# The first weight tile ahead of x and the identity on SyncE's DMA queue

## The chip, the cores and the metric

The kernel runs on the 8 cores of one Trainium2 chip. Each core works on 2 of the 16 batches, and nothing passes between cores while it runs. The metric is the device time of the slowest core, in microseconds.

## The reference, cut to what matters

Four decoder layers act on a hidden state `x` of 16 x 64 tokens by 512 channels. Each layer adds a cross attention and a feed-forward part, both scaled by the tanh of a gate:

```
x = x + tanh(g_xattn[0]) * L0_xattn(layernorm(x), ctx, Wq, Wk, Wv, Wo)    # 32 heads of 128, 4 key/value heads
x = x + tanh(g_ffn[0])   * L0_ffn(layernorm(x), ...)                      # quantized SwiGLU
... three more layers: rotary attention and LoRA experts, attention and
    routed LoRA, Fourier autocorrelation and a SwiGLU of 1376
```

In layer 0 the keys and values are made of the context and the normalized latents together: `hidden = concat([context, layernorm(x)])`, `k = hidden @ Wk`, `v = hidden @ Wv`, `q = layernorm(x) @ Wq`. So the first product needs the first weight tile, the context and x.

## The kernel before, in words

A core holds its 128 tokens on the 128 partitions. All weights come in 65 tiles, which `plan` (L350) numbers by first use: tile 0 is Wv of layer 0, tile 1 the first quarter of layer 0's queries, tile 16 a part of layer 0's Wo, tile 20 the second half of layer 1's Wv, tile 23 the down projection of layer 0's feed-forward part. Most tiles are 128 x 2048 float32, 1 MB; tile 23 is half that.

A tile goes through three stations. SyncE issues its DMA from HBM into one of seven `raw` buffers (L552). ScalarE copies it into a `split` buffer as float32r, the high part (step `HI`, L1015). VectorE subtracts that from the raw tile, which gives the low part (step `LO`, L1209). TensorE then forms each product in three passes: high by high, high by low, low by high (L605, L623). Four `split` buffers stand against seven raw ones. SyncE waits before each tile from the eighth on for the `LO` of the tile seven earlier, whose buffer it takes.

SyncE's program (from L535) walks the tiles in order. Ahead of tile `i` it issues every entry of the list `INPUTS` whose last field is at most `i` and that has not been issued yet. All loads go onto one queue. x is 256 KB (2 KB on each of 128 partitions), the identity 64 KB, the context 256 KB, the gates 8 KB.

The order of the work on each engine is written out by hand. `START` reads:

```
LN:a0 LO TURN:a0 WARM:q1:8:9 hi TURN:ctx HI LO lo SPREAD:ctx LO WARM:q1:5:103 lo hi LO WARM:q1:7:102 hi LO HI VALUES:0:0 hi
```

Each engine runs its own part of these steps in this order and waits on semaphores where it needs another engine. TensorE's part is: `TURN:a0` transposes the normalized x (L655; four transposes, which need x, its layer norm and the identity); `WARM` multiplies the identity by itself 8 times into bank q1, with no use made of the product (L642; each shows as two MATMUL instructions); `TURN:ctx` transposes the context; 12 more warming products; then `VALUES:0:0` (L623, bank_s), `VALUES:0:1` and `QUERIES:0:0` (L605).

The layer norm ahead of `TURN:a0` is on VectorE, with the root on GpSimd (L1226 to L1233, L1628). ScalarE makes the high parts of the transposed latents, then the first half of tile 0's high part, then those of the context, then the second half of tile 0, then `SPREAD` (L1041), which puts the context's transposed high and low parts between the latents in `hid`. `VALUES:0:0` reads `hid`, so it waits for `SPREAD`. Its first eight products need only the high part of tile 0.

Later in layer 0, GpSimd's step `GAIN0` (L1601, L1605) multiplies tile 23 in its raw buffer by the feed-forward scale as soon as it has landed. Around it VectorE makes the low parts of tiles 17 to 20; `OUT:0` (L1203) ends the attention of layer 0.

Of the kernel before, what the change touches and what calls it, by code (L numbers as in the profile page):

```python
# [17 lines left out]
P = 128  # L18
B, S, D = 16, 64, 512
# [31 lines left out]
F32, F32R, BF16 = mybir.dt.float32, mybir.dt.float32r, mybir.dt.bfloat16  # L51
I32, U32 = mybir.dt.int32, mybir.dt.uint32
# [298 lines left out]
def plan():  # L351
# [28 lines left out]
    for step in main:  # L380
# [4 lines left out]
        else:  # L385
# [7 lines left out]

INPUTS = [("x", D, F32, 0), ("ident", P, F32, 0), ("ctx", D, F32, 1), ("gates", 16, F32, 1), ("pos", P, I32, 8),
          ("rope", POSITIONS // P * 2 * P, F32, 8), ("mask", BC * S, I32, 8), ("ffn0", 3 * D + 3 * I0, F32, 12),
          ("route1", KC * ROUTER + EXPERTS + P, F32, 26), ("bias2", D + 16, F32, 32), ("fourier", FOURIER * P, F32, 36)]

# [1 line left out]
def build(nc, dram, y):  # L401
# [21 lines left out]
    with ExitStack() as ctx:  # L423
# [3 lines left out]
        def sem(name):  # L427
            return ctx.enter_context(nc.semaphore(name))

        done = {e: sem(e + "_done") for e in ENGINES}  # L430
        pe_done, act_done, dve_done, pool_done = (done[e] for e in ENGINES)
        loaded = {name: sem("loaded_" + name) for name, *_ in INPUTS}
        tile_in = [sem("tile_in%d" % i) for i in range(RAW_SLOTS)]
# [101 lines left out]
        @block.sync  # L535
        def _(sp):
            waiting = list(INPUTS)
            offset = 0
            for i in range(len(tiles) + 1):
                while waiting and (waiting[0][3] <= i or i == len(tiles)):  # L540
                    name = waiting.pop(0)[0]
                    if name == "fourier":

                        sp.wait_ge(dve_done, at("dve", ("DOWN0",), "x"))
                    sp.dma_start(loads[name], dram[name]).then_inc(loaded[name], 16)
                if i == len(tiles):
                    break
                slot, cols = i % RAW_SLOTS, tiles[i][1]
                if i >= RAW_SLOTS:

                    sp.wait_ge(dve_done, at("dve", ("LO", i - RAW_SLOTS, 1), "lo"))
                sp.dma_start(raw[slot][:, 0:cols], dram["weights"][offset:offset + P * cols].rearrange("(p c) -> p c", p=P)  # L552
                             ).then_inc(tile_in[slot], 16)
                offset += P * cols
            sp.wait_ge(dve_done, at("dve", ("ADD3",), "x"))
            sp.dma_start(y, x[:, :]).then_inc(stored, 16)
            for e in ENGINES:
                sp.wait_ge(done[e], number[e])
            sp.wait_ge(stored, 16)
# [1211 lines left out]
```

## Time and profile before

| | us |
|---|---|
| median of 3 runs | 311.55 (311.26 to 311.59) |
| the profiled execution | 310.99 |
| its span, slowest core (core 5) | 309.2 |
| spans of the 8 cores | 306.3 to 309.2 |
| TensorE busy in the span | 288.4 |
| VectorE busy | 245.0 |
| ScalarE busy | 200.0 |
| DMA, over the span | 68.04 MB, mean 220 GB/s |

The profile is of one execution, on core 5. Its times run from the core's first instruction. A busy share is a mean over a stage; what a stage waits for is read from the timeline and from the chain of waits, which is followed back from the last instruction.

### The profile page before, as it was taken

The numbers are of one execution on the slowest core, as the hardware profiler recorded it, in microseconds if no ns is written. First come the engines' busy times: TensorE is split into PE (matmuls) and PEld (weight loads), VectorE is DVE, ScalarE is ACT, GpSimd is POOL, SyncE is SP. The second block draws the span as 40 slices with busy tenths as digits, with TensorE's granted clock in tenths as the row PEclk, the third lists the DMA queues.
The fourth block names the chain that finished last, engine by engine and source line by source line (L and its number), as shares of the span: only waits on it lengthen the run. The fifth ranks groups of instructions, "written<-read, shape, count | busy, mean of one in ns | idle before, by whom it ended". The sixth has DMA issues, their size and how long they took to land.

```text
span 309.2 us, 4535 instructions; the slowest of 8 cores (306.3 to 309.2 us)
## 1 busy us (share of the span) xinstructions
PE 288.4 (93%) x1586; PEld 243.2 (79%) x1586; DVE 245.0 (79%) x379; ACT 200.0 (65%) x382; POOL 59.5 (19%) x50
## 2 busy tenths in 40 slices
PE   1999999999999897999999999999998887799997
PEld 2889888888887685878888888789997655488886
DVE  2476899799689897999979598567377788798992
ACT  2577898898864754679876885134698951565650
POOL 0000023121432222258233400000023101100000
PEclk9999999999999997999999999799999999999999
DMA  5999999999999485689945959533653688302000
GB/s 169 320 322 337 331 335 336 331 338 342 306 328 301 140 260 184 219 259 272 309 141 220 290 141 298 206 122 138 191 169 137 213 252 268 136 2 102 0 3 34
DMA packets 11111, 68.04 MB, mean 220 GB/s; under 512 B 1360, under 2 KB 1744, under 8 KB 4048
## 3 DMA queue, kind: packets, MB, share of 16 engines
q1 hardware_dynamic: 11088, 67.74, 67.4%
q8 instruction: 13, 0.21, 0.3%
q14 instruction: 10, 0.08, 0.1%
HBM read 67.47 MB, written 0.26 MB: 219 GB/s over the span
## 4 chain that ended last, share of the span: by engine, by line
PE 77%; DVE 10%; ACT 4%; DMA 3%; issue 3%; POOL 2%; SPq 0%; POOLq 0%; ACTq 0%; DVEq 0%
PE bank_q L623 21%; PE bank_o L623 21%; PE bank_s L759 5%; PE bank_q L605 5%; PE bank_s L623 5%; PE bank_v L780 5%; DVE split L1209 3%; DMA ctx_sb<-in_ctx 3%; PE bank_t L738 3%; PE bank_p L768 3%; ACT split L1015 2%; PE bank_v L642 1%; POOL prob L1590 1%; DVE x_sb L1203 1%; ACT prob L1086 1%
## 5 line engine op out<-in xcount | busy, mean ns | idle before, releaser
L1209 DVE TENSOR_TENSOR split<-raw,split 128x1024 fp32r<-128x1024 f32 (+4 forms) x94 | 147.7, 1589 | 9.5 <-ACT split L1015 9.4
L1015 ACT ACTIVATE split<-raw 128x1024 fp32r<-128x1024 f32 (+5 forms) x99 | 121.0, 1250 | 14.2 <-DMA raw<-in_weights 6.9
L623 PE MATMUL bank_o<-split,OT 128*128 128x512 f32 (+1 forms) x240 | 60.7, 404 | 0.0
L623 PE MATMUL bank_q<-split,hid 128*128 128x512 f32 (+1 forms) x240 | 58.7, 393 | 0.0
L623 PEld LDWEIGHTS bank_o<-split,OT 128*128 128x128 f32 (+1 forms) x240 | 44.2, 189 | 9.8 <-DVE OT L1341 0.2
L623 PEld LDWEIGHTS bank_q<-split,hid 128*128 128x128 f32 x240 | 43.7, 188 | 8.2
L1590 POOL TENSOR_TENSOR prob<-prob,sinv 128x512 f32<-128x512 f32 (+1 forms) x20 | 25.4, 1270 | 111.0 <-DVE sinv L1334 111.0
L1086 ACT ACTIVATE prob<-bank_s,bias 128x128 f32<-128x128 f32 (+1 forms) x80 | 26.6, 347 | 9.3 <-DVE bias L1325 9.3
L1574 POOL TENSOR_TENSOR qn<-rotary 128x512 f32<-128x512 f32 x9 | 17.9, 1994 | 29.5 <-DVE rotary L1288 29.5
L780 PE MATMUL bank_v<-PT,V 128*128 128x256 f32 (+1 forms) x80 | 20.8, 382 | 0.8 <-ACT PT L1015 0.8
L759 PE MATMUL bank_s<-KT,QT 128*128 128x128 f32 (+2 forms) x160 | 20.6, 272 | 0.0
L759 PEld LDWEIGHTS bank_s<-KT,QT 128*128 128x128 f32 (+1 forms) x160 | 19.8, 191 | 0.7 <-issue 0.3
L605 PE MATMUL bank_q<-split,hid 128*128 128x512 f32 (+2 forms) x72 | 18.1, 402 | 2.2 <-DVE hid L1249 1.2
L605 PEld LDWEIGHTS bank_q<-split,hid 128*128 128x128 f32 x72 | 13.5, 204 | 6.1 <-ACT hid L1015 2.3
L1325 DVE TENSOR_REDUCE bias<-bank_s 128x4 f32<-128x512 f32 (+1 forms) x20 | 11.6, 578 | 7.9 <-PE bank_s L759 7.9
L1341 DVE TENSOR_TENSOR OT<-bank_v,OT 128x512 fp32r<-128x512 f32 (+1 forms) x20 | 13.7, 683 | 5.0 <-ACT OT L1015 4.8
L780 PEld LDWEIGHTS bank_v<-PT,V 128*128 128x128 f32 (+1 forms) x80 | 14.0, 184 | 3.3 <-ACT PT L1015 1.0
L1086 ACT ACTIVATION_READ_ACCUMULATOR prob<-bank_s,bias 128x1 f32 x80 | 16.5, 206 | 0.0
L1628 POOL TENSOR_TENSOR ln<-ln,lnp 128x1 f32<-128x1 f32 x8 | 4.4, 554 | 61.2 <-DVE ln L1229 61.2
L1015 ACT ACTIVATE OT<-bank_v 128x512 fp32r<-128x512 f32 (+1 forms) x20 | 12.0, 600 | 5.2 <-PE bank_v L780 5.2
L623 PE MATMUL bank_s<-split,hid 128*128 128x512 f32 (+2 forms) x72 | 15.1, 360 | 0.0
L1015 ACT ACTIVATE PT<-bank_p 128x512 f32<-128x512 f32 x20 | 12.1, 605 | 2.4 <-PE bank_p L768 2.3
(230 smaller groups left out, 381.7 us busy)
## 6 DMA issues: line engine op xcount, KB each, us to landing
raw<-in_weights SPq DMA_DIRECT2D x54, 1024.0 KB, 8.7
raw<-in_weights SPq DMA_DIRECT2D x7, 768.0 KB, 6.4
inv<-in_ffn SPq DMA_DIRECT2D x1, 1152.0 KB, 23.5
four<-in_fourier SPq DMA_DIRECT2D x1, 832.0 KB, 9.3
rope_sb<-in_rope SPq DMA_DIRECT2D x1, 512.0 KB, 19.6
raw<-in_weights SPq DMA_DIRECT2D x1, 512.0 KB, 11.6
raw<-in_weights SPq DMA_DIRECT2D x1, 384.0 KB, 9.2
route_sb<-in_route SPq DMA_DIRECT2D x1, 324.0 KB, 7.8
```

The lines of the kernel that those rows point to most:

```text
L605: mm = pe.matmul(out, rows[k][a], columns[k][b], start=a == b == k == 0, stop=a == 1 and k == n - 1)
L623: mm = pe.matmul(out, lhs[i][a], rhs[i][b], start=first and i == a == b == 0, stop=last and i == len(lhs) - 1 and (a, b) == passes[2][:2])
L738: mm = pe.transpose(bank["t"][0:hd, c * P:(c + 1) * P], qn[g % 2][:, c * hd:(c + 1) * hd], ident[:, :])
L759: mm = pe.matmul(bank[o][:, t * n:(t + 1) * n], QT[g % 2][0:hd, t * P:(t + 1) * P], KT[0:hd, k0:k0 + n], start=lay != 1, stop=lay != 1 or ...
L780: mm = pe.matmul(bank["v"][0:hd, b * n:(b + 1) * n], V[:, v0:v0 + hd], PT[:, b * n:(b + 1) * n], start=True, stop=True)
L1015: act.activation(dst, src, ACT.Copy, **scaled).then_inc(act_done, one(step, event))
L1086: ins = act.activation(dst, bank["s%d" % (g % 2)][:, t * n:(t + 1) * n], ACT.Exp, bias=bias[:, c:c + 1], scale=-1.0, accum_out=ssum[:, c:c ...
L1209: dve.tensor_tensor(w[:, 1, half(i, h)], raw[i % RAW_SLOTS][:, half(i, h)], f(w[:, 0, half(i, h)]), ALU.subtract).then_inc(dve_done, one(s ...
L1325: dve.tensor_reduce(bias[:, c:c + G], bank["s%d" % (g % 2)][:, 0:G * n].rearrange("p (t k) -> p t k", t=G), AX_X, ALU.min).then_inc(dve_do ...
L1341: dve.tensor_tensor(lo, bank["v"][0:hd, :].rearrange("p (b g q) -> p b g q", b=BC, g=G), f(hi), ALU.subtract).then_inc(dve_done, one(step, ...
L1574: pool.tensor_tensor(dst[:, :], turned[0][:, :], turned[1][:, :], ALU.add).then_inc(pool_done, one(step, "out"))
L1590: pool.tensor_tensor(pr, pr, inv, ALU.mult).then_inc(pool_done, one(step, "p"))
```

## The change

The entries of x and the identity in `INPUTS` get the last field 1 in place of 0. At `i` = 0 nothing is then due, and SyncE issues tile 0 first. Ahead of tile 1 it issues x, the identity, the context and the gates, in the order of the list. The queue's order goes from x, identity, tile 0, context, gates, tile 1 to tile 0, x, identity, context, gates, tile 1. Bytes, sizes, buffers, waits and the order of every other engine stay.

```diff
-INPUTS = [("x", D, F32, 0), ("ident", P, F32, 0), ("ctx", D, F32, 1), ("gates", 16, F32, 1), ("pos", P, I32, 8),
+INPUTS = [("x", D, F32, 1), ("ident", P, F32, 1), ("ctx", D, F32, 1), ("gates", 16, F32, 1), ("pos", P, I32, 8),
           ("rope", POSITIONS // P * 2 * P, F32, 8), ("mask", BC * S, I32, 8), ("ffn0", 3 * D + 3 * I0, F32, 12),
```

The loop that reads the list, unchanged:

```
for i in range(len(tiles) + 1):
    while waiting and (waiting[0][3] <= i or i == len(tiles)):
        name = waiting.pop(0)[0]
        ...
        sp.dma_start(loads[name], dram[name]).then_inc(loaded[name], 16)
```

## Rows read from the trace of the kernel before

**Rows 1.** The page's head, and its chain of waits by engine.
```profile
span 309.2 us, 4535 instructions; the slowest of 8 cores (306.3 to 309.2 us)
...
PE 77%; DVE 10%; ACT 4%; DMA 3%; issue 3%; POOL 2%; SPq 0%; POOLq 0%; ACTq 0%; DVEq 0%
```

**Rows 2.** Pieces of that chain in order of time: start us, us, what.
```profile
2.09 8.76 DMA ctx_sb<-in_ctx
...
11.55 2.68 PE bank_q L642 x24
14.23 5.61 PE bank_s L623 x24
...
85.08 2.82 PE bank_o L623 x12
...
87.98 1.92 ACT split L1015
```

**Rows 3.** Timeline of SyncE: start us, issue us, what is issued.
```profile
0.73 0.38 SPq L545 DMA_DIRECT2D x_sb<-in_x  x1
...
1.63 0.42 SPq L552 DMA_DIRECT2D raw<-in_weights  x1
2.09 0.43 SPq L545 DMA_DIRECT2D ctx_sb<-in_ctx  x1
```

**Rows 4.** First DMAs: KB, us from issue to landing; the first row is tile 0.
```profile
raw<-in_weights SPq DMA_DIRECT2D x1, 1024.0 KB, 8.6
...
x_sb<-in_x SPq DMA_DIRECT2D x1, 256.0 KB, 3.0
ctx_sb<-in_ctx SPq DMA_DIRECT2D x1, 256.0 KB, 8.8
...
gates_sb<-in_gates SPq DMA_DIRECT2D x1, 8.0 KB, 8.5
```

**Rows 5.** Timeline to 20 us: start us, us, engine, line, [idle before <-releaser].
```profile
3.73 0.69 DVE L1226 BATCH_NORM_STATS2 ln<-x_sb 128x6 f32<-128x512 f32 x1 [2.88 <-DMA x_sb<-in_x]
...
6.19 0.66 PE L655 MATMUL bank_t<-ident_sb,zn 128*128 128x128 f32 x2 [6.19 <-DVE zn L1233]
...
7.07 3.42 PE L642 MATMUL bank_q<-ident_sb 128*128 128x128 f32 x16
10.21 1.06 ACT L1015 ACTIVATE split<-raw 128x1024 fp32r<-128x1024 f32 x1 [2.52 <-DMA raw<-in_weights]
...
10.90 0.44 PE L655 MATMUL bank_t<-ident_sb,ctx_sb 128*128 128x128 f32 x2 [0.41 <-DMA ctx_sb<-in_ctx]
...
12.87 1.06 ACT L1041 ACTIVATE hid<-ctxT 128x1024 fp32r<-128x1024 f32 x1
...
13.99 5.85 PE L623 MATMUL bank_s<-split,hid 128*128 128x512 f32 x24
```

**Rows 6.** Windows: busy us of PE, PEld, DVE, ACT, POOL; clock, DMA share, GB/s.
```profile
3.00:4.00 1.00, 0.00 (x0) 0.00 (x0) 0.27 (x1) 0.00 (x0) 0.00 (x0) 1.00 0.49 167
...
5.00:6.00 1.00, 0.00 (x0) 0.00 (x0) 0.50 (x1) 0.00 (x0) 0.46 (x1) 1.00 0.44 127
...
60.00:90.00 30.00, 30.00 (x160) 25.49 (x159) 24.83 (x28) 26.18 (x54) 7.98 (x6) 1.00 0.99 327
```

**Rows 7.** Around tile 23: its DMA, then VectorE's, GpSimd's and TensorE's timelines.
```profile
raw<-in_weights SPq DMA_DIRECT2D x1, 512.0 KB, 11.6
...
74.55 2.28 DVE L1209 TENSOR_TENSOR split<-raw,split 128x2048 fp32r<-128x2048 f32 x1
...
83.50 1.23 DVE L1209 TENSOR_TENSOR split<-raw,split 128x1024 fp32r<-128x1024 f32 x1 [0.47 <-ACT split L1015]
...
89.93 3.88 DVE L1209 TENSOR_TENSOR split<-raw,split 128x2048 fp32r<-128x2048 f32 x1 [0.52 <-ACT split L1015]
...
88.62 3.04 POOL L1605 TENSOR_TENSOR raw<-raw,inv 128x1024 f32<-128x1024 f32 x1 [6.10 <-DMA raw<-in_weights]
...
105.20 0.66 PE L801 MATMUL bank_p<-ident_sb,q 128*128 128x128 f32 x4 [0.68 <-DVE q L1366]
```

## The prediction, made before the changed kernel was run

> **What bounds the kernel now.** I read the page's chain of waits first: 77% of the span is TensorE's own work and 3% a DMA [rows 1]. Then the chain's pieces in order of time show where that DMA is. It is the context's load, issued at 2.09 us and landed 8.76 us later, at 10.85. Right behind it TensorE transposes the context, warms, and begins the values of layer 0 at 14.23; from there to the product that begins at 85.08 and ends at 87.90 every piece of the chain is TensorE's, and only at 87.98 does it pass to ScalarE [rows 2]. The windows agree: from 60 to 90 us TensorE is busy for 30.00 of 30 us at the full clock [rows 6]. So whatever moves the start of the values moves the first 88 us as a block, and a weight that lands earlier is worth nothing there unless the opening waits for it.
>
> The opening is read from two timelines. SyncE issues x at 0.73, tile 0 at 1.63, the context at 2.09 [rows 3]. TensorE's opening is a line of steps in fixed order: x's statistics begin when x has landed, at 3.73; its transposes at 6.19; the 16 warming instructions at 7.07, to 10.49; the context's transposes at 10.90, after an idle 0.41 us for the context; the spreading on ScalarE runs 12.87 to 13.93; the values begin at 13.99 [rows 5]. There is thus a slack of only 0.41 us between the end of the line that starts with x and the context's landing. x may land up to 10.90 - 10.49 = 0.41 us later, at 4.14, before the values start later.
>
> **The change part by part.** Four DMAs stand in a new order on one queue; no instruction is added or dropped on any engine.
>
> *SyncE's issues.* Three issues of some 0.4 us each are permuted. Tile 0 is issued at 0.73 in place of 1.63, x and the identity some 0.45 us later than before, the context at 2.09 as before, and all that follows it as before [rows 3]. The 0.45 us of issue is contained in x's landing below and is not added.
>
> *Tile 0.* It lands earlier. Before, it landed at 1.63 + 8.6 = 10.2 us, with 320 KB of x and identity ahead of it [rows 3, 4]. ScalarE then began the high part at 10.21, right after a wait for it [rows 5]. The values didn't wait for that: their releaser was the spreading, which waits for the context. The gain is 0. ScalarE's half of the tile sits behind the transposed latents in its order, so it now starts after them in any case.
>
> *x.* This is the term that counts. The queue lets little overtake: the gates' 8 KB, issued at 2.56, took 8.5 us to land, against 3.0 us for x's 256 KB at the head of the queue [rows 4]. They landed at 11.1, behind the context. So I take x to land behind the whole of tile 0. Before, the first 256 + 64 + 1024 = 1344 KB had landed by 10.21 [rows 5]. Now x completes the first 1024 + 256 = 1280 KB, 64 KB fewer. Tile 0's 1024 KB took 10.21 - 3.73 = 6.48 us beyond x, so 64 KB are worth 0.4 us, and x lands at 9.8. The upper bound is 10.2, the same bytes as before. The lower bound supposes that the slow stretches of the beginning (167 GB/s from 3 to 4 us, 127 from 5 to 6, against 327 later [rows 6]) come from the small leading loads and vanish with them: 1.05 MB at 0.327 MB per us are 3.2 us, and x lands at 3.73 + 3.2 = 6.9. I choose 9.8, nearer the row that shows a full tile at the start of this very execution.
>
> The Trainium skill bears on that rate. Its page "DMA: Bandwidth & Descriptors", section Specifications, gives about 358 GB/s as the limit of one core's share of HBM. At that rate tile 0 would hold x back by an estimated 2.9 us, x would land at 6.7, and the time would rise by some 2.5 us, not by the figure below. The rows speak against it at this place, since tile 0's megabyte took 6.48 us behind x, less than half that rate.
>
> *TensorE's line.* From x's landing to the transposes it is 6.19 - 3.73 = 2.46 us, and from there to the end of the warming 10.49 - 6.19 = 4.30 us [rows 5]. With x at 9.8 the transposes begin at 12.26 and the warming ends at 16.56. The identity is 64 KB behind x and is needed only 2.46 us later: 0. The context has long landed, so its transposes begin at 16.56 in place of 10.90, which is 5.66 us later. Behind them the same steps follow: transposes, two copies, half of tile 0, spreading. TensorE is in order, so nothing behind can pass ahead. The start of the values moves by **+5.66 us**. The first warming runs slow here as before: its 16 instructions took 3.42 us, 0.21 us each [rows 5], and the 24 of the second one 2.68, 0.11 us each [rows 2]. All 16 at the later pace would be 1.6 us less, which is the most that an earlier rise of the clock could give; TensorE starts from idle as before, so I count 0, and 0.5 us either way in the range.
>
> *What hides it.* Nothing to 87.9 us, since the chain is TensorE's alone. The weights are delivered by a queue that is 99% busy from 60 to 90 us [rows 6], and they land about when they did, so they only come to wait for TensorE instead of the reverse. That matters in one place. Tile 23, issued when VectorE's `LO` that ended at 76.8 had freed its buffer, took 11.6 us to land, most of it in line behind other tiles. With an issue 5.66 us later, there is still 5.9 us for a half-size tile, so I expect it at about 88.5 as before, and GpSimd's multiplication at 88.6. Before, this stood beside VectorE's `LO` of tile 20, which took 3.88 us in place of the 2.28 of the same shape at 74.55, a loss of 1.6 us [rows 7]. In the shifted program it falls on what VectorE did at 83.0 in the old count.
>
> What that is worth lies between two ends. If the slowed instruction's 1.6 us are simply gone, VectorE finishes layer 0 earlier, but TensorE can use only the 0.68 us that it then waited for VectorE's quantized values at 105.20: -0.68 us. If the slowing moves with GpSimd's 3.04 us, it meets the `LO` at 83.50, which would be held to about 83.0 + 3.0 = 86.0; VectorE is busy for 24.83 of the 30 us from 60 to 90 [rows 6] and has little room to catch up, so the `LO` of tile 20 would begin late by nearly what it saves: 0. The slowed row speaks for this end: 88.62 + 3.04 + 2.28 = 93.94 us, and it ended at 93.81, as if it had done nothing until GpSimd was through. I take **-0.2 us**.
>
> The Trainium skill has a rule for this too: by its page "SBUF — State Buffer", section "Who interferes with whom", the two engines share one pair of ports under an exclusive lock, and the later one is blocked for the whole instruction of the other. The 93.94 against 93.81 agrees. By that rule the held time moves to another `LO` and isn't gained; by a mere sharing of bandwidth, half of the 1.6 us might be.
>
> *Behind 106 us.* The DMA queue is no longer full, each tile is issued when its buffer is free, and everything is released by something already shifted: 0.
>
> *Sum.* 5.66 - 0.2 = +5.46 us. The profiled execution took 310.99 us (span 309.2 and 1.8 around it), so its like would take 316.4. The median of the runs is 0.56 above that execution; from the median the forecast is 311.55 + 5.46 = 317.0 us. Bounds of this case: x at 10.2 and nothing given back, and 0.5 for the clock, 311.55 + 6.06 + 0.5 = 318.1; x at 9.0, the clock 0.5 early and 0.68 given back, 311.55 + 4.86 - 1.18 = 315.2.
>
> **The rivals.**
>
> *The opening stream is fast.* Mechanism and line as above, but x at 6.9. The values start 6.9 + 6.76 - 10.90 = 2.76 us later: 311.55 + 2.8 - 0.2 = 314.1 us. For it: those two slow windows fall where the small leading loads end. Against: the same bytes have to be moved by 10.2 us in the rows, and tile 0's landing is one of them.
>
> *x overtakes (not slower).* The 16 DMA engines might take packets of several loads in turn, and x, an eighth of each engine's first work in small pieces, would land by 4.14 us while tile 0 is still coming. The slack of 0.41 us hides it, the context still ends the opening at 10.85, and the time is 311.5; if the front of the queue then also runs fuller, the context lands earlier by up to the 0.41 us at which the warming's end takes over: 311.1. It decides from x at 4.14 us; past that each us costs one. Against it are the gates' 8.5 us.
>
> *The weights bound the layer.* If the queue, 99% busy, and not TensorE sets the end of layer 0, most of the delay is made up by 90 us, and only what the queue's own gaps lose is left: 311.55 + 0.3 = 311.9 us. Speaking for it: the busy share, and GpSimd's idle 6.10 us for tile 23. Against: GpSimd's wait isn't in the chain, and the chain has no DMA behind 10.85 us.
>
> *More is given back.* The 1.6 us come off VectorE and, with less crowding, off TensorE as well: 311.55 + 5.66 - 1.6 = 315.6 us.
>
> **How the numbers follow.** The forecast has a chance of 0.70, the fast stream 0.12, x overtaking 0.06, the weights as the bound 0.04, more given back 0.06, and something slower than the upper bound, such as a late rise of the clock, 0.02. The predicted time is the forecast's, 317.0 us. The range 314.5 to 318.0 holds nearly all of the forecast's case, the one with more given back, and a third of the fast stream's (x between 7.5 and 9). 0.2%, 0.6 us, is about what a measurement of this kernel can tell from no change. Slower by more: 0.90 (forecast, fast stream, more given back, the last). Within 0.2%: 0.08 (x overtaking and the weights' case, but for the 0.02 in which x overtaking brings the context early enough to be seen). Faster: 0.02.
>
> **What would show it right or wrong.** Tile 0 lands at about 9.4 us and x at 9.8; the wait ahead of x's statistics grows from 2.88 to about 9 us. TensorE's first transposes begin at about 12.3, the context's at 16.6 with no wait for the context, the values at 19.7. The chain begins with x's DMA in place of the context's. The end of the product at 87.90 moves to 93.6. ScalarE's waits for weights between 14 and 40 us go. Tile 23 still lands near 88.5, and the `LO` of tile 20 takes 2.3 us, that of tile 17 up to 3 us more. If x lands before 5 us, the order of the queue was the failed step; if it lands near 7, the rate; if it lands at 9.8 and the time rises by less than 4 us, it was the claim that nothing hides the shift.

## The result, and the profile of the changed kernel

The changed kernel takes 313.65 us (median of 6 runs, 313.09 to 314.49), the kernel before 311.38 us (6 runs, 310.98 to 311.59). The ratio is 1.0075, with an interval of 1.0058 to 1.0091: slower by 2.3 us. The forecast was +5.46 us (317.0), so the direction held and less than half of the size came; the time lies below the range of 314.5 to 318.0.

One chip used below granted TensorE about 0.905 of its clock throughout (E1 to E4) and another about 0.96 on one die (E9 to E12), so that the kernel before takes 328.2 and 317.4 us there and these experiments are read only by their difference from it; otherwise, executions in which one die fell below the other are left out of medians, ratios and mean spans.

The page's head and its chain by engine, after:

```profile
span 311.5 us, 4535 instructions; the slowest of 8 cores (309.8 to 311.5 us)
...
PE 76%; DVE 13%; ACT 4%; POOL 3%; issue 2%; DMA 2%; SPq 0%; POOLq 0%; ACTq 0%; DVEq 0%
```

The chain's pieces in order of time (start us, us, what):

```profile
1.17 5.95 DMA x_sb<-in_x
7.14 0.70 DVE ln L1226
...
14.08 2.68 PE bank_q L642 x24
16.76 5.60 PE bank_s L623 x24
...
83.35 2.81 PE bank_o L623 x12
86.16 0.88 PE bank_v L780 x4
87.06 0.61 ACT OT L1015
```

Against [rows 2] the first link is x's DMA in place of the context's, and TensorE's second warming starts at 14.08 in place of 11.55: +2.53 us. From there it is TensorE again, up to 87.04. [Rows 2] are of core 5, the longest before; these are of core 0, the longest after. The opening in the timeline (start us, us, engine, line, idle before it and its releaser), core 0:

```profile
0.73 0.38 SPq L552 DMA_DIRECT2D raw<-in_weights  x1
1.17 0.42 SPq L545 DMA_DIRECT2D x_sb<-in_x  x1
...
7.14 0.69 DVE L1226 BATCH_NORM_STATS2 ln<-x_sb 128x6 f32<-128x512 f32 x1 [6.28 <-DMA x_sb<-in_x]
...
9.59 0.66 PE L655 MATMUL bank_t<-ident_sb,zn 128*128 128x128 f32 x2 [9.59 <-DVE zn L1233]
...
10.47 3.17 PE L642 MATMUL bank_q<-ident_sb 128*128 128x128 f32 x16
...
13.48 0.38 PE L655 MATMUL bank_t<-ident_sb,ctx_sb 128*128 128x128 f32 x2
...
16.52 3.75 PE L623 MATMUL bank_s<-split,hid 128*128 128x512 f32 x15
```

The first loads (KB, us from issue to landing), core 0:

```profile
raw<-in_weights SPq DMA_DIRECT2D x1, 1024.0 KB, 5.8
x_sb<-in_x SPq DMA_DIRECT2D x1, 256.0 KB, 5.9
ctx_sb<-in_ctx SPq DMA_DIRECT2D x1, 256.0 KB, 7.8
ident_sb<-in_ident SPq DMA_DIRECT2D x1, 64.0 KB, 6.9
```

x is at VectorE at 7.14 us where I had put 9.8. Then the line runs nearly as forecast: 2.45 us to the first transposes ([rows 5]: 2.46), 3.89 more to the context's transposes (I had 4.30), which wait for nothing, and 3.04 to the values ([rows 5]: 3.09; their row above is cut at 20 us). The two windows of a microsecond each that [rows 6] showed as slow are now fast, and the slow place has moved behind the tile (busy us of PE, PEld, DVE, ACT, POOL; clock, DMA share, GB/s):

```profile
3.00:4.00 1.00, 0.00 (x0) 0.00 (x0) 0.00 (x0) 0.00 (x0) 0.00 (x0) 1.00 1.09 410
4.00:5.00 1.00, 0.00 (x0) 0.00 (x0) 0.00 (x0) 0.00 (x0) 0.00 (x0) 1.00 0.99 354
5.00:6.00 1.00, 0.00 (x0) 0.00 (x0) 0.00 (x0) 0.00 (x0) 0.00 (x0) 1.00 0.84 287
...
7.00:8.00 1.00, 0.00 (x0) 0.00 (x0) 0.83 (x2) 0.00 (x0) 0.00 (x0) 1.00 0.81 140
```

Read from all eight cores of both profiled executions (means, with the lowest and highest core):

| | before | after | difference |
|---|---|---|---|
| x landed | 3.86 (3.5 to 4.1) | 7.93 (7.0 to 9.2) | +4.07 |
| tile 0 landed | 10.05 (9.7 to 10.4) | 7.18 (6.0 to 8.4) | -2.88 |
| context landed | 10.91 (10.7 to 11.2) | 10.08 (9.2 to 11.1) | -0.83 |
| values begin | 14.19 | 17.73 (16.2 to 19.5) | +3.54 |
| layer 0's first addition (L1203) | 96.72 | 100.13 | +3.41 |
| span of a core | 307.44 | 310.71 | +3.27 |
| span of the slowest core | 309.2 | 311.5 | +2.3 |

The eight cores don't open alike any more. Per core, after (span, mean granted clock of TensorE):

```profile
core 0: 311.5 us, clock 0.989
core 1: 310.0 us, clock 1.000
...
core 4: 310.6 us, clock 1.000
core 5: 311.2 us, clock 0.989
core 6: 310.8 us, clock 1.000
```

The values begin at 16.52 on core 0 and 16.31 on core 5, at 19.35 on core 4 and 19.52 on core 6. Yet the early cores are the longest. What evens it out lies far behind the opening: two stretches in which some cores are granted less clock. Core 0 has both (first two rows), core 1 neither (last two; windows as above):

```profile
110.00:150.00 40.00, 36.75 (x205) 30.58 (x204) 36.67 (x55) 26.48 (x49) 17.18 (x10) 0.96 0.74 240
180.00:210.00 30.00, 29.34 (x156) 24.89 (x155) 23.12 (x34) 14.44 (x20) 1.82 (x3) 0.94 0.64 186
...
110.00:150.00 40.00, 36.57 (x213) 30.72 (x214) 37.96 (x55) 27.92 (x51) 17.18 (x10) 1.00 0.72 232
180.00:210.00 30.00, 28.95 (x161) 24.02 (x161) 23.27 (x34) 14.70 (x22) 1.46 (x3) 1.00 0.66 202
```

Inside such a stretch the granted clock is 0.50, the lower of its two levels (1.2 GHz; core 0, 122.5 to 125 us and 201 to 203 us). Ahead of the first one TensorE was busy for 3.95 of the 6 us from 115 to 121. From layer 0's first addition to the end a core takes 209.2 to 209.4 us with neither stretch (mean clock 1.000), 210.4 to 210.8 with one, 211.9 to 212.2 with both (clock 0.989). Whatever happens in the opening, this rest has one of three lengths.

### The profile page after: what moved, and what is told of

It is laid out like the page before. It is cut to its first block, busy times and chain, and to the rows that moved or that the text cites. A ratio compares the mean times of both kernels' runs of the same rounds, so it can differ in the third digit from the quotient of the medians.

```text
span 311.5 us, 4535 instructions; the slowest of 8 cores (309.8 to 311.5 us)
## 1 busy us (share of the span) xinstructions
PE 287.7 (92%) x1586; PEld 243.0 (78%) x1586; DVE 245.4 (79%) x379; ACT 199.6 (64%) x382; POOL 59.3 (19%) x50
## 4 chain that ended last, share of the span: by engine, by line
PE 76%; DVE 13%; ACT 4%; POOL 3%; issue 2%; DMA 2%; SPq 0%; POOLq 0%; ACTq 0%; DVEq 0%
PE bank_q L623 21%; PE bank_o L623 20%; PE bank_q L605 5%; PE bank_s L759 5%; DVE split L1209 5%; PE bank_s L623 5%; PE bank_v L780 5%; PE bank_t L738 3%; PE bank_p L768 2%; DMA x_sb<-in_x 2%; PE bank_q L642 2%; PE bank_v L642 1%; POOL prob L1590 1%; DVE x_sb L1203 1%; ACT split L1015 1%
## 5 line engine op out<-in xcount | busy, mean ns | idle before, releaser
L655 PE MATMUL bank_t<-ident_sb,zn 128*128 128x128 f32 x12 | 2.7, 314 | 12.4 <-DVE zn L1233 9.6
```

## The experiments

Theory, after the result: TensorE's fixed line from x's landing carries the delay one for one, and the missed step is x's landing; the identity's 64 KB ahead of a tile cost far more than their bytes. Rivals: that x's late landing is a matter of one queue's order, or of the bytes ahead; and that the rest of the kernel gives part of the delay back.

**E1: the identity moved ahead of x, behind tile 0** (diff against the changed kernel).

```diff
-INPUTS = [("x", D, F32, 1), ("ident", P, F32, 1), ...
+INPUTS = [("ident", P, F32, 1), ("x", D, F32, 1), ...
```

> The changed kernel with identity and x exchanged behind tile 0 (order tile 0, identity, x, context). Means over the eight cores of the changed kernel: tile 0 lands at 7.1 us, x at 8.0, identity at 8.7. Theory A (small-piece loads are dear on the queue out of proportion to their bytes, about 0.7 us for the identity's 64 KB): x lands at about 8.7, 0.7 us later, and the time is 0.3 to 0.7 us above the changed kernel's 313.7. Rival (only bytes count, 64 KB at 0.3 MB per us): x lands 0.2 us later, at 8.2, and the time doesn't move. Tile 0 lands at 7.1 under both.

Measured (2 runs): x landed at 8.73 us (mean of cores), the values began at 18.35, and the mean span of a core rose by 4.45 us over the kernel before on that chip. x is 0.80 us later than in the changed kernel, but only 0.67 later than in E4, which has the changed order on this chip, and 0.33 later than in E5. So the identity's 64 KB cost x 0.3 to 0.8 us in this place, and E1 can't tell whether that is more than the 0.4 of my sum.

**E2: x alone ahead of tile 0** (against the kernel before).

```diff
-INPUTS = [("x", D, F32, 0), ("ident", P, F32, 0), ...
+INPUTS = [("x", D, F32, 0), ("ident", P, F32, 1), ...
```

> Order x, tile 0, identity, context: the identity alone goes behind tile 0. Theory A (what delayed tile 0 to 10.0 us in the kernel before was small loads at the head, the identity's 512-byte pieces above all): tile 0 lands at about 8.0 to 8.5. Rival (bytes and issue slots only): tile 0 is 64 KB and one issue of 0.45 us earlier, 9.3 to 9.6. The opening now waits for the identity, about 1 us behind tile 0: with A the identity lands at 9.2 and the values start at 9.2 + 4.3 + 3.1 = 16.6 (before 14.2), so the time is 2.0 to 2.4 us above the kernel before, 313.6; with the rival 10.3, 17.7 and about 314.5.

Measured: ratio 1.0076 (1.0036 to 1.0116), from 3 runs. x landed at 3.68, tile 0 at 8.39, the identity at 8.82, and the first transposes had to wait for the identity; the values began at 16.23. On the same chip, E3 has both small loads ahead and its tile 0 at 9.81. So taking the identity out from ahead of the tile brings it 1.4 us, of which 0.46 is the earlier issue. And the identity belongs in front as much as x: moving it alone behind the tile costs about as much time as the whole change, within that interval.

**E3: the kernel before with 25 pairs of warming in place of 8**, which delays the values with every load in its old place.

```diff
-START = """LN:a0 LO TURN:a0 WARM:q1:8:9 hi ...
+START = """LN:a0 LO TURN:a0 WARM:q1:25:9 hi ...
```

> The kernel before with its old order of loads and 25 warming products in place of 8 ahead of the context's transposes: the opening is 3.5 us later on every core (17 x 0.234 = 4.0 us, less 0.4 to 0.5 of slack), which is the mean by which the values start later in the changed kernel, and no load is moved. Theory B (the start of the values moves everything one for one, and the slowest core's rise was only 2.3 us in the changed kernel because the cores with a late opening weren't the ones with two stretches of low granted clock): every core's layer 0 ends 3.5 us later and the time rises by 3.5 us, to 314.9. Rival (something behind the opening gives about 1 us back, whatever delays it): 2.3 to 2.6 us, 313.8. Second rival (a later start keeps TensorE's clock up in the two later stretches): fewer low stretches over the cores and under 2.5 us.

Measured: x at 3.70 and tile 0 at 9.81, much as before; the values began at 17.47, 3.3 us later than the 14.19 of the kernel before (read on another chip), and the mean span of a core rose by 3.58 (one run: 331.88, +3.65). E1, E2 and E3 each lengthen the mean span by 0.3 us more than their values begin behind 14.19 (4.45 for 4.16, 2.32 for 2.04, 3.58 for 3.28). No opening of the kernel before was profiled on this chip; one at 13.9, as in E11, would account for the 0.3. Then a delay of the opening arrives whole at the end here, whether TensorE or a load causes it.

**E4: the changed kernel without its first warming and the third** (5 pairs stay).

```diff
-START = """LN:a0 LO TURN:a0 WARM:q1:8:9 hi ... WARM:q1:7:102 hi LO HI ...
+START = """LN:a0 LO TURN:a0 hi ... hi LO HI ...
```

> The changed order of loads with the first 8 and the last 7 warming products left out, 5 left between the context's transposes and the values. With the theory that x's lateness costs because the line x, transposes, warming, context's transposes is in order: the context's transposes begin 1.0 us after those of the latents where the context has landed, 3 us earlier than in the changed kernel on cores where x is late, and the time falls by 2.0 to 3.0 us, to about 311.2, that of the kernel before. Rival (the time is set elsewhere, or a cold TensorE pays it back in slower values): falls by under 1 us.

Measured: ratio 1.0078 (1.0054 to 1.0103); the values began at 15.75 and the mean span rose by 2.27 over before. TensorE's opening, core 0:

```profile
10.49 0.66 PE L655 MATMUL bank_t<-ident_sb,zn 128*128 128x128 f32 x2 [10.49 <-DVE zn L1233]
...
12.25 0.66 PE L655 MATMUL bank_t<-ident_sb,ctx_sb 128*128 128x128 f32 x2 [0.67 <-DVE hid L1249]
...
15.70 6.55 PE L623 MATMUL bank_s<-split,hid 128*128 128x512 f32 x24 [0.23 <-ACT hid L1041]
```

The warming sits in the line as forecast: without it, only 1.76 us lie between the two transposes instead of 3.89. But its work is not free to drop. On core 0 the 24 products of the values take 6.55 us, against 5.96 in E1 on that core, and from the values to layer 0's first addition the cores take 93.1 to 94.5 us, against 93.2 to 93.5 with the full warming. Against E1, the values came 2.6 us earlier (0.7 of it x's own), and 2.2 reached the end.

**E5: the changed kernel again**, beside E6 to E8 on one chip, with 26 runs of the kernel before that count. No edit.

> The changed kernel itself, beside the kernel before and the three kernels below on one chip. In the first measurement the mean start of the values over the cores moved by 3.5 us and the time by 2.3. Theory B (one for one, the rest is which cores lose time to stretches of low clock): core by core the end of layer 0 is later by what its own start of the values is later, and the time of the slowest core rises by 2.3 to 4.5 us according to which core lost clock. Rival (a constant part, about 1 us, is given back behind the opening): every core's end of layer 0 is about 1 us less late than its start of the values.

Measured: ratio 1.0083 (1.0055 to 1.0111), median 313.85. x landed at 8.40 (mean of cores), tile 0 at 7.16, the values began at 18.16. x's landing differs by half a microsecond from one execution to another, the result doesn't. Over the runs, the mean span of a core rose by 2.59 us (307.79 to 310.38) and that of the slowest core by 2.39.

**E6: the kernel before with x and the identity in one load** of 640 columns.

```diff
-INPUTS = [("x", D, F32, 0), ("ident", P, F32, 0), ("ctx", D, F32, 1), ...
+INPUTS = [("first", D + P, F32, 0), ("ctx", D, F32, 1), ...
...
-        x, ctxn, zn = sb("x_sb", D), sb("ctx_sb", D), sb("zn", D)
+        first, ctxn, zn = sb("first_sb", D + P), sb("ctx_sb", D), sb("zn", D)
+        x, ident = first[:, 0:D], first[:, D:D + P]
```

> The order of before, but x and the identity laid side by side in memory and brought in by one load of 640 columns ahead of tile 0. The experiments before had tile 0 landing at 7.0 us at the head, 8.4 with x ahead, 9.9 with x and the identity ahead: 1.5 us for each load, 256 KB or 64 KB. Theory A1 (a fixed cost of each load or of its 512-byte pieces): tile 0 lands at 8.5 and the context at 9.6; the warming's end at 10.5 then bounds the context's transposes, and the time falls by 0.3 to 0.4 us against before. Rival A2 (the cost goes by what stands ahead, in bytes): tile 0 at 9.9 and no change.

Measured: ratio 0.9979 (0.9958 to 1.0000), median 310.76. The joined load landed at 4.3, tile 0 at 8.87 (before 10.05, and 9.57 in E11), the context at 9.94 (before 10.91, and 10.54 in E11). The same 320 KB in one load instead of two bring what stands behind them 0.6 to 1.2 us forward. The values begin at 13.99 only, 0.2 us earlier, since TensorE's line takes over where the context stops being late.

**E7: x, the identity, the context and the gates in one load**, and the values begun on half a tile.

```diff
-INPUTS = [("x", D, F32, 0), ("ident", P, F32, 0), ("ctx", D, F32, 1), ("gates", 16, F32, 1), ...
+INPUTS = [("first", 2 * D + P + 16, F32, 0), ...
...
-START = """LN:a0 LO TURN:a0 WARM:q1:8:9 hi TURN:ctx HI LO lo ...
+START = """LN:a0 TURN:a0 WARM:q1:4:9 TURN:ctx hi SPREAD:ctx lo hi lo ...
```

> The opposite of the change: x, identity, context and gates in one load of 1168 columns ahead of tile 0, the spreading ahead of tile 0's second half on ScalarE, 4 warming products between the two groups of transposes in place of 8 and 9 in place of 12 behind, and the values begun on tile 0's first half. Theory (the opening ends with the last of x's line and of tile 0; both can be done by 12 us): x lands at 4.3, tile 0 at 9.0 or before, the values start at 11.7 on the mean in place of 14.2, and the time falls by 2.0 to 2.5 us. Rival (the weights behind are then late, since tile 1 comes 3.2 us after tile 0 in any case, and the gain is spent waiting for tiles 1 to 3): 0.5 us or less. A cold TensorE at the start of the values would take up to 1 us off the gain.

Measured: ratio 0.9999 (0.9973 to 1.0024). x and the rest were there at 5.38, tile 0 at 9.86, the values began at 13.97, and layer 0 took 83.4 us from there, against 82.9 in E6. The values came no earlier than in E6 and the expected 2.0 to 2.5 us weren't gained. The edit moves the loads, the warming and the first product together, so it doesn't tell which of them lost; the tile came a microsecond later than in E6.

**E8: tile 0 first on SyncE's queue, x and the identity issued by ScalarE** at the same moment (against the changed kernel).

```diff
+                    if name in ("x", "ident"):
+                        continue
...
+            for name in ("x", "ident"):
+                act.dma_start(loads[name], dram[name]).then_inc(loaded[name], 16)
```

> Tile 0 first on SyncE's queue as in the changed kernel, x and the identity issued from ScalarE, on its own queue, at the same moment. Theory (x is late because it stands behind tile 0 in one queue, whose loads are served in order): on another queue x lands by 5 us while tile 0 is coming, the context's transposes are bounded by the context's landing or the warming, and the time is that of before or up to 0.5 us less. Rival (it is the DMA engines' work, not the order in the queue, that x waits for): x lands near 8 as in the changed kernel and the time is the changed kernel's.

Measured: ratio 1.008 (1.0054 to 1.0106), median 313.72; x reached VectorE at 9.03 (8.1 to 10.0), the values began at 18.72. Core 0: the issues, x's load (KB, us to landing), and what the two queues moved from 2.4 to 5.5 us (packets, MB, share; q10 is ScalarE's):

```profile
0.72 0.41 ACTq L1016 DMA_DIRECT2D x_sb<-in_x  x1
0.73 0.38 SPq L554 DMA_DIRECT2D raw<-in_weights  x1
```
```profile
x_sb<-in_x ACTq DMA_DIRECT2D x1, 256.0 KB, 8.1
```
```profile
q1 hardware_dynamic: 99, 0.81, 69.3%
q10 hardware_dynamic: 101, 0.21, 33.5%
```

x was issued 0.01 us ahead of the tile, on a queue where nothing stood before it, and took 8.1 us. My theory that the order within one queue was what held x fell here. Yet most of x did overtake the tile: 0.21 of its 0.26 MB had been taken up by 5.5 us, 101 of its 128 packets of 2 KB. The last of them ended only at 8.25, and the landing came at 8.81. The tile paid too: it landed at 8.82 (mean of cores) in place of 7.18. The Trainium skill, page "DMA: Bandwidth & Descriptors", section "Queues, rings and completion order", says that a load's semaphore increment lands only after every earlier write of that DMA engine, across its queues. E8 doesn't show this rule at work: x's own data came late, and the increments themselves are not in the trace.

**E9: only the first half of tile 0 (512 KB) ahead of x.**

```diff
+            sp.dma_start(raw[0][:, 0:TILE // 2], tile0[:, 0:TILE // 2]).then_inc(half_in, 16)
...
+                if i == 0:
+                    sp.dma_start(raw[0][:, TILE // 2:TILE], tile0[:, TILE // 2:TILE]).then_inc(tile_in[0], 16)
```

> Tile 0's load cut in two halves of 512 KB (4 KB on each partition); the first half is issued ahead of x and the identity, the second behind them. Means over cores so far: x lands at 3.9 us with nothing ahead, at 8.0 and 8.4 with the whole tile ahead (two profiles), which is 4.1 to 4.5 us for 1 MB. Theory (x waits in proportion to the bytes ahead of it): x lands at 6.0, the transposes of the context are bounded by the end of the first warming at 12.8, the values start 1.8 us later than before, the time rises by 1.2 to 1.8 us. Rival (x waits for the load ahead as a whole, with a fixed part, or is served only when nothing of tile 0 is left, both halves included): x lands at 7 or later, the time rises by 2.3 us or more.

Measured: the half landed at 7.01, x at 7.92 (7.1 to 8.8), the identity at 8.59; the mean span of a core rose by 2.98 over the kernel before. The first loads of core 0, to which the second half tile belongs in the first row:

```profile
raw<-in_weights SPq DMA_DIRECT2D x2, 512.0 KB, 6.3
x_sb<-in_x SPq DMA_DIRECT2D x1, 256.0 KB, 6.4
ident_sb<-in_ident SPq DMA_DIRECT2D x1, 64.0 KB, 6.3
```

Half the bytes ahead, and x is as late as behind the whole tile (7.93). In the first 8 us a landing time isn't a sum of bytes over a rate.

**E10 to E12: the delay by warming again, on the chip of E9:** 25 pairs, the kernel before unchanged, and 42 pairs.

```diff
-START = """LN:a0 LO TURN:a0 WARM:q1:8:9 hi ...
+START = """LN:a0 LO TURN:a0 WARM:q1:42:9 hi ...
```

> The kernel before with 25 warming products in place of 8: the first look at it had one undisturbed run, on a chip with TensorE's clock at 0.905 throughout, where it rose 3.6 us. Two stretches of low clock cost a core 2.7 us together (one 1.2, none 0); of the kernel before's cores 25% had both, of the changed kernel's 6 to 12%. Theory C (the later start itself makes the two stretches rarer, whatever delays it): fewer than 15% of the cores have both, the mean span over the cores rises by 3.3 to 3.7 us less the lost stretches, and the time of the slowest core by 2.5 to 3.0. Rival (the loads' new order does it, or chance): 25% as before and the time rises by 3.5.

> The kernel before, profiled a second time, for the spread of its opening between executions. Its first profile had x landing at 3.9 us on the mean of the eight cores, the values starting at 14.2 (13.8 to 14.8), and the attention of layer 0 ending at 96.7. If the opening is fixed by the context's landing, the second profile agrees within 0.3 us; if the first profile was an early one, up to 1 us of the difference between start of the values (+3.5 and +4.0 us) and mean span (+2.6 to +3.0 us) is explained by it.

> The kernel before with 42 warming products in place of 8: a second dose, the opening 34 x 0.234 = 8.0 less 0.4, that is 7.5 us later on every core. Theory B (one for one in the mean): the mean span over the cores rises by 7.0 to 7.6 us. Rival (the stream of weights, 99% busy to 90 us, has by then caught up, and a later TensorE leaves it idle, or something is given back): at most 6 us. Theory C says that the share of cores with both low stretches depends on how late the start is: it is again not 25%. If it is 25% here and under 15% with 25 products, the share goes up and down with the shift.

Measured: against E11's 13.91 us the values began 3.69 us later in E10 and 6.76 later in E12, and the mean span of a core rose by 2.95 and 6.83. On the better die of that chip (cores 0 to 3) the openings were 3.78 and 6.81 us later and the spans 3.12 and 6.26 longer; E9, with its opening moved by a load, is alike (3.63 and 3.18). So 0.5 to 0.7 us of a delay don't arrive there, and no more for twice the delay. Layer 0 shows such a part: from the values to its first addition this die took 84.35 us in E11, 83.93 in E10, 83.47 in E12 and 83.50 in E9 (means). But this die isn't at full clock either: it was granted 0.81 in two stretches of layer 0 (E11, core 0: 21 to 29 and 70 to 77 us), and its mean clock over the runs was 0.986 in the kernel before and in E10, 0.987 in E9 and 0.988 in E12. How much of the 0.5 to 0.7 us is clock, these runs don't separate. E10's Theory C failed: 16 of the 32 cores of this die had a mean clock of 0.983 or less, as a core with both low stretches has here, against 12 of 44 in the kernel before, so a later start by itself doesn't make them rarer.

**E13: 64 KB in long rows, in the identity's old place.** The identity goes behind tile 0, as in E2, and between x and the tile stands a load of 32 rows of 2 KB into a buffer that nobody reads.

```diff
+                    if name == "x":
+                        sp.dma_start(extra[0:32, 0:512], dram["weights"][0:16384].rearrange("(p c) -> p c", p=32)).then_inc(extra_in, 16)
```

> The kernel before with the identity behind tile 0 and, in its place, 64 KB of weights loaded into an unused buffer as 32 rows of 2 KB (the identity is 128 rows of 512 bytes). A landing read so far, mean of 8 cores: tile 0 at 8.41 us with x alone ahead of it, 9.5 to 10.0 with x and the identity. If 64 KB cost by their bytes, tile 0 lands at 8.41 + 0.45 (one issue later) + 0.2 = 9.1 or less. If every load costs about a microsecond whatever its shape, it lands at 9.7 to 10.0. If the many short rows of the identity are the cost, it lands near 9.0.

**E14: the same with 2 KB**, 128 rows of 16 bytes.

```diff
+                        sp.dma_start(extra[0:128, 0:4], dram["weights"][0:512].rearrange("(p c) -> p c", p=128)).then_inc(extra_in, 16)
```

> As the one before, but the extra load is 2 KB, 128 rows of 16 bytes. If the cost goes by the number of rows or of loads, tile 0 lands at 9.7 to 10.0 as behind the identity; if by bytes, at 8.41 + 0.45 = 8.9 or less. With the run before this one: long rows cheap and short rows dear means rows; both dear means loads; both cheap means bytes plus the issue.

Measured (one run each): tile 0 landed at 10.02 us in E13 and at 10.08 in E14 (means of cores), against 8.39 with x alone ahead (E2) and 10.05 with the identity. The loads of E14, core 0 (KB, us to landing):

```profile
raw<-in_weights SPq DMA_DIRECT2D x1, 1024.0 KB, 8.2
x_sb<-in_x SPq DMA_DIRECT2D x1, 256.0 KB, 3.3
...
extra<-in_weights SPq DMA_DIRECT2D x1, 2.0 KB, 3.0
```

Both are dear, so neither bytes nor rows are the cost, but the load itself: one more load at the head of the queue makes the tile 1.6 to 1.7 us later, whether it carries 64 KB or 2. With the identity as that load the tile landed between 9.57 (E11) and 10.05, so 1.2 to 1.7 us later than in E2, whose 8.39 is one execution on another chip. The issue's 0.46 us is part of it; the rest, 0.7 to 1.2 us, passes between issue and landing, and no row shows why.

**E15: the changed order, with x and the identity in one load behind tile 0** (E6's edit, and `0` turned into `1` for the joined load).

```diff
-INPUTS = [("first", D + P, F32, 0), ...
+INPUTS = [("first", D + P, F32, 1), ...
```

> The changed order with x and the identity joined in one load of 640 columns, behind tile 0. In the changed kernel x landed at 7.95 and the identity at 8.66. If x's lateness is that of any load behind a tile, the joined load lands at 8.0 to 8.6 and the time is that of the changed kernel (+2.3 us over before) or up to 0.6 us more. If the number of loads in the queue slows x too, the joined load lands at or before 7.9 and the time is at or below +2.1.

Measured: ratio 1.008 (1.0054 to 1.0106), median 313.82; tile 0 at 7.08, the joined load at 8.88 (8.0 to 9.9), the values at 18.78. The time is the expected one, both expectations of the landing missed: it lands nearly as late as the identity did in E5 (9.07), 0.5 to 1.0 us later than x by itself. Joining helps whoever stands behind the joined load, not the load.

**E16: x and the identity in one load ahead of the tile, and the first warming cut from 8 pairs to 6.**

```diff
-START = """LN:a0 LO TURN:a0 WARM:q1:8:9 hi ...
+START = """LN:a0 LO TURN:a0 WARM:q1:6:9 hi ...
```

> x and the identity in one load ahead of tile 0, as in the best kernel so far (0.9979 of before), and the first warming cut from 8 to 6 pairs, 4 instructions of 0.21 us, so that TensorE is ready for the context 0.86 us earlier. There the context landed at 9.9 and the values began at 13.99. If the line of TensorE ended the opening, the values begin up to 0.8 us earlier and the time is 310.0 to 310.3; if the context or tile 0 ends it, or the clock rises later, nothing or a loss of up to 0.5 us: 310.8 to 311.3.

Measured: ratio 0.9963 (0.9940 to 0.9986), median 310.09 of 12 runs, against 311.28 for the kernel before. It is 0.4% faster than the kernel before, and so also faster than the changed one. On core 0 the values begin at 12.94:

```profile
7.50 2.57 PE L644 MATMUL bank_q<-first_sb 128*128 128x128 f32 x12
9.90 0.38 PE L657 MATMUL bank_t<-first_sb,ctx_sb 128*128 128x128 f32 x2
...
12.94 3.28 PE L625 MATMUL bank_s<-split,hid 128*128 128x512 f32 x13
```

Over the runs its mean core span is 307.05 us against 307.88 for the kernel before, -0.83, where E6 alone gave -0.28 on another chip. The profiled execution took 311.3, longer than the median, and has one core whose context came at 11.4 and its values at 15.99; with it the mean start is 13.98, no earlier than E6's. So the gain is measured in the time, and its place is seen on single cores only.

## Why the prediction was right in direction and wrong in size

**The chain and the line of TensorE: right.** The read that the start of the values moves the first 88 us as a block held: the values came 3.54 us later, layer 0's first addition 3.41. E3 reproduces it with no load moved, and E10 and E12 but for 0.5 to 0.7 us. ScalarE's waits for weights between 14 and 40 us are gone on core 0, as forecast. The line's steps came within 0.4 us of the forecast's, 0.25 of it a faster warming (3.17 for 3.42), inside the half microsecond that I had left for it. The context, the wait for which ended the opening before, had landed by then on every core.

**x's landing: wrong, and the main failure.** The step that failed is "64 KB are worth 0.4 us, and x lands at 9.8". It took the bytes landed by 10.21 us in the kernel before and assumed that they come at the same pace in any order. Measured: 7.93 us (8.40 in E5), 1.9 us (1.4) less. E13 and E14 show what was mis-sized: the identity's cost ahead of the tile is that of a load, 1.2 to 1.7 us in place of 0.4, the same for 2 KB. Tile 0 lands at 6.7 to 7.2 us with nothing ahead, 8.4 with x, 8.9 to 9.0 with x and the identity joined, 9.6 to 10.1 with two loads. x behind the tile then needs only 0.8 us more than the tile (1.2 in E5). The landing of tile 0 behind two loads, from which I drew my rate, contained about 2.9 us of their cost. I had named this case, with 6.9 us as its bound, and given it 0.12: it was the nearest of all cases (314.1). Its closeness is partly luck: x comes a microsecond later than its 6.9, and about a microsecond of the opening's delay is missing at the end. The argument against it, "the same bytes have to be moved by 10.2 us", supposed that the queue was at its rate in the kernel before, which its own windows contradicted [rows 6]. The page "DMA: Bandwidth & Descriptors" of the Trainium skill lists 6.15 us for one transfer of 1 MB issued from GpSimd, without the issue and with the neighbouring core idle (section Bandwidth, Measured); this case's tile at the head of the stream took 6.4 from issue to landing on average, 5.8 on core 0, with all cores loading. The estimate of the section Specifications, x at 6.7, which I set aside for my rows, missed by 1.2 us, mine by 1.9.

**That all of the opening's delay but 0.2 us reaches the end of the slowest core: wrong.** My sum was made for one core and taken for the slowest, and how cores differ was never weighed. In the two profiled executions, of +3.54 us in the mean opening 0.13 is given back in layer 0 and 0.14 behind it, which leaves +3.27 in the mean span, but +2.3 for the slowest core: that one opened early (16.52) and has both low-clock stretches, and of the five cores that opened after 17 us none had both. The pair overstates this. Over all runs, the mean span of the changed kernel is 310.48 us (310.38 in E5) against 307.79 and 307.88 for the kernel before on two other chips, +2.6 to +2.7, and in E5 the slowest core rose by 2.39 for 2.59 in the mean. So which core is the slowest is worth about 0.2 us, and the larger part is missing on every kind of core: in E5 a core with neither stretch is 3.06 us longer than before, one with one stretch 2.61, for an opening 3.97 later. Together 0.9 to 1.4 us of the delay don't reach the mean span; layer 0 shows 0.13 to 0.27 of that, and the rest stays open, since only one execution of each shows its opening. On the chip of E1 to E3 nothing of the kind is seen, if the kernel before opens there as in E11.

The share of cores with both stretches, over the runs of E5's chip, fell from 0.25 (before) to 0.06 (E5) and 0.03 (E8), and the slowest core had both in 20 of 26 runs before and in 3 of 9 of E5. In the changed kernel, E5, E8 and E13 to E15, none of the 33 cores that began the values at 17.75 us or later had both, of the 15 earlier ones 7 had. I drew that bound after seeing the cores. Against a late opening as the cause stand E9 and E10, where cores that began at 18.05 to 18.32 had both, and the share over the runs rose (14 and 16 of 32, before 12 of 44). What decides which cores get both stays open.

**Tile 23 and GpSimd's multiplication: right in mechanism, nearly in size.** Forecast: the tile lands near 88.5, GpSimd begins at about 88.6, and the slowed `LO` becomes another one. The rows of after, first VectorE, then GpSimd, then TensorE:

```profile
88.30 7.87 DVE L1209 TENSOR_TENSOR split<-raw,split 128x1024 fp32r<-128x1024 f32 x4
...
89.01 2.74 POOL L1605 TENSOR_TENSOR raw<-raw,inv 128x1024 f32<-128x1024 f32 x1 [4.13 <-DMA raw<-in_weights]
...
107.56 0.66 PE L801 MATMUL bank_p<-ident_sb,q 128*128 128x128 f32 x4 [0.67 <-DVE q L1366]
```

The row of four mixes two forms. The chain shows them apart (core 0 after, first two rows); below them stand the same three `LO` before, on core 5, and GpSimd before, on core 1:

```profile
88.38 5.16 DVE split L1209 x3
93.89 2.28 DVE split L1209
...
85.92 3.48 DVE L1209 TENSOR_TENSOR split<-raw,split 128x1024 fp32r<-128x1024 f32 x3
...
89.81 4.36 POOL L1605 TENSOR_TENSOR raw<-raw,inv 128x1024 f32<-128x1024 f32 x1 [7.63 <-DMA raw<-in_weights]
```

Tile 20's `LO` is back at 2.28 us, and three others took 5.16 in place of 3.48: the loss moved, 1.6 us there and 1.7 here. GpSimd begins 0.39 us later than [rows 7] though the values begin 2.5 us later, and TensorE still waits 0.67 us for the quantized values (0.68 before): the end "nothing" of my two ends, on this core. In the means, layer 0 from the values on took 82.53 us before, 82.40 after, 82.26 in E5: -0.13 and -0.27, for -0.2 forecast. That the mean fits is partly luck, because core 5's slowed `LO`, on which my sum rests, is the case of only half of the cores. Before, VectorE was held on four cores (3.88 us), where layer 0 took 83.0 to 83.2 us, and GpSimd on the other four (3.7 to 4.6 us), where it took 82.0. After, an `LO` is held on seven cores, and layer 0 takes 82.8 to 83.0 us on three of them, 82.0 to 82.4 on the others.

**Tile 0's gain, SyncE's issues, and behind 106 us: right.** The tile came 2.88 us earlier and nothing used it. The rest behind layer 0's first addition has the same three lengths in both kernels. ScalarE's part of tile 0 begins at 10.99, behind the transposed latents, as said.

**The rivals.** x overtaking: fell, twice (7.93 behind the tile in its queue, 9.01 beside it on another, E8), though in E8 four fifths of x's packets did pass ahead; its landing is that of the last. The weights as the bound: fell, by E3 and E12. More given back: not in layer 0, where I had put it; 0.9 to 1.4 us are missing at the end, at a place that no run shows.

## What to carry to other kernels

At the start of a kernel count the loads ahead of the one that matters, not their bytes: here one more small load cost the tile behind it 1.2 to 1.7 us, even at 2 KB, and joining two gave 0.6 to 1.2 back. What starts the longest in-order line goes to the head of the queue, and a landing time must not be rescaled from another order of loads; a window that shows half the usual rate says that something other than bytes is being paid. That most of a load passes ahead of a large one helps nobody, as its landing waits for its last packet (8.25 and 8.81 us in E8). And one core's profile is one case: before a sum rests on a row of it, see whether the other cores have that row too, and forecast the slowest core from many runs, not from one pair.

## What the runs showed of the hardware

- A load of 2 KB at the head of the queue delays a tile behind it as much as one of 64 KB: 10.08 us in E14 and 10.02 in E13, against 8.39 without (E2).
- Half a megabyte ahead of x delays it as much as a whole one: x at 7.92 and 7.93 us (E9 and the changed kernel).
- A second queue is no way round a large load: x issued by ScalarE at 0.72 us landed 8.1 us later on core 0 (E8), although 101 of its 128 packets had been taken up by 5.5 us, and the tile landed at 8.82 in place of 7.18 (means).
- With a tile in front, two neighbouring cores open unequally: in the changed kernel x's statistics began at 7.14 and 9.19 us on cores 0 and 1, at 8.97 and 7.01 on cores 4 and 5. With the small loads first (the kernel before) the cores lay within 0.7 us. No run tested why.
- Two stretches at a granted clock of 0.50, near 119 to 127 and 194 to 205 us, cost 1.2 to 1.5 us each and come to each core or not, so that the rest of the kernel lasts 209.3, 210.5 or 212.0 us.
- When GpSimd's multiplication and a `LO` of VectorE meet, one of the two is held: before, VectorE's took 3.88 us in place of 2.28 on four cores, and GpSimd's 3.7 to 4.6 in place of 2.4 to 3.0 on the other four.
